# Second product of two expert mixtures turned: stationary weights in three rounded passes

## The chip, the core and the metric

The kernel runs on one core of a Trainium2 chip, as one launch. The metric is the device time of that launch in microseconds (us).

## What is computed

A decoder of four layers on x of 8 x 128 tokens with 128 features, in fp32. Each layer adds an attention (or a state-space block), a cross attention and a feed-forward part to x. Three of the feed-forward parts are mixtures of eight experts of the same size (128 to 512 to 128), all of which are computed for all 1024 tokens, and whose gates pick afterwards. Layer 1 (GELU) and layer 3 (ReLU, sigmoid gates) are the two "later mixtures" of this document:

```python
# layer 1: top_p is zero but for two experts per token
h = jax.nn.gelu(jnp.einsum('bsd,edh->bseh', x, w1) + b1, approximate=False)
expert_out = jnp.einsum('bseh,ehd->bsed', h, w2) + b2
sel = jnp.take_along_axis(expert_out, top_i[..., None], axis=2)
return (top_p[..., None] * sel).sum(axis=2)
# layer 3: weights = probs * (probs > 0.5)
h = jax.nn.relu(jnp.einsum('td,edh->eth', x_flat, W1) + b1[:, None, :])
expert_out = jnp.einsum('eth,ehd->etd', h, W2) + b2[:, None, :]
combined = jnp.einsum('te,etd->td', weights, expert_out)
```

## The kernel before

The code writes every engine's queue out by hand, with semaphores between them; no scheduler decides anything. x stays in SBUF as `k.x` (128 tokens of a sequence on the partitions, 8 sequences, 128 features) for the whole program. PSUM is one tensor of eight banks, `k.ps` (the name "banks" in rows); SBUF names in rows are `keep`, `work` and `rounded` (the last typed for rounded fp32).

`Experts` is a mixture. Its work is cut into 16 items n, each an expert e and a half h of the tokens (512 tokens). The order (`self.order`) is (0,0), (1,0), (0,1), (1,1), then (e,0), (e,1) for e = 2 to 5 as items 4 to 11, then (6,0), (7,0), (6,1), (7,1) as items 12 to 15.

For each item:
- `layer1` (TensorE, L899): the first product, turned: weights stationary, 512 tokens moving. Four chunks c of 128 hidden features, each in banks 0 to 3, as three passes in rounded fp32: w1 high x x high, w1 low x x high, w1 high x x low. 12 matmuls of 512 columns.
- `hidden` (ScalarE, L978): bias and activation of each chunk out of its bank into `k.hT[n % 2]`, 128x512 each.
- `layer2` (TensorE, L922): the second product in plain fp32, with the hidden features of 128 tokens stationary and w2 moving: 4 token blocks x 4 chunks = 16 matmuls, which the trace shows as 32 records since each fp32 one is two passes. The result has tokens on the partitions, in bank 4 + n % 2.
- `add` (VectorE, L1071): four operations, one per token block, that multiply the result by the gate of that token and expert (a number per partition) and add it to `k.x`.

TensorE's queue has `layer1` of item n+1 ahead of `layer2` of item n, so ScalarE's work lies beside the first product. ScalarE may start item n when `layer2` of n-2 is done; TensorE's `layer2` waits until the sums of n-2 have left the bank.

VectorE also splits w1 of experts 2 to 7 into high and low part (`split_w1` and `split`, a cast at L1039 and a subtraction at L1040), at item 1, 2, 4, 6, 8 and 10. GpSimd does this for experts 0 and 1 ahead of the mixture, and in the mixture has only the power of the following norm (L150). SyncE's queue (`sync`, L813 and L816) loads w1 and w2 of an expert, 256 KB each, into two buffers each: w1 when the split of expert e-2 is done, w2 when the last product of expert e-2 is done.

The gates `k.w` are turned once on TensorE (`turn_weights`) into `k.wT_small` (64 rows, token block and expert, by 128 tokens), from which `biases` makes the sum of the expert biases. After item 13 all of half 0 is in x, and the next norm's statistics follow on VectorE; after item 15 half 1. In the last item of layer 3's mixture each token block has its own bank and its own signal, and the output goes out block by block.

## Time and profile before

| | |
|---|---|
| Time before, two runs | 992.68 and 1004.95 us, median 998.81 |
| The profiled execution | 990.32 us |
| Its span, first to last instruction | 988.5 us |
| Granted TensorE clock, mean | 1.000 |
| Busy: TensorE, VectorE, ScalarE, GpSimd | 930.4, 607.8, 489.3, 347.3 us |

The profiled execution is one run with the hardware profiler; its span lies 1.8 us below its own time. It is 8.5 us below the median of the two runs. Busy times are shares of that one span. A busy matmul row says that the engine had work in flight, and the ends of matmuls are modelled, so the distance from start to start tells more than a duration. Lines are those of the kernel before.

### The profile page before, as it was taken

Reading aid. Unit: us, or ns where it says so; the run is one execution under the profiler, and the core shown is the slowest. Engines: PE = TensorE matmul, PEld = TensorE weight load, DVE = VectorE, ACT = ScalarE, POOL = GpSimd, SP = SyncE. Lnnn points to the kernel's source line nnn. Section 1 sums busy time; section 2 is a strip of 40 time slices with the busy share of each in tenths; the row PEclk is TensorE's granted clock in tenths of the full one; section 3 lists DMA queues with packets and bytes.
Section 4 is the critical chain, followed back from the end, with each engine's and each line's share of the span. In section 5 each row is a group of like instructions: output and inputs, shape, how many; then the busy total and the mean of one; then the engine's idle time right before and its main releaser. Section 6 shows DMA issues by size and latency. Waiting matters only on the chain.

```text
span 988.5 us, 17384 instructions
## 1 busy us (share of the span) xinstructions
PE 930.4 (94%) x6708; PEld 700.3 (71%) x6708; DVE 607.8 (61%) x1289; ACT 489.3 (50%) x1120; POOL 347.3 (35%) x439
## 2 busy tenths in 40 slices
PE   7998999999899899999999998999999998899999
PEld 4656889975575789984433347777767885678998
DVE  7877735378877652230999986544667478854222
ACT  2765434447526554444666634443435557733443
POOL 4852199945236200010466853212120036410000
PEclk9999999999999999999999999999999999999999
DMA  6700011100010011103000001000000000001011
GB/s 127 203 24 13 1 43 44 33 23 1 2 44 1 12 43 44 32 1 128 1 0 0 1 1 44 1 1 1 1 1 1 2 1 2 6 7 44 22 43 33
DMA packets 32180, 25.49 MB, mean 26 GB/s; under 512 B 3612, under 2 KB 28384, under 8 KB 31843
## 3 DMA queue, kind: packets, MB, share of 16 engines
q1 hardware_dynamic: 32099, 24.39, 8.5%
q8 instruction: 54, 0.88, 0.4%
q14 instruction: 27, 0.22, 0.1%
HBM read 23.85 MB, written 0.52 MB: 25 GB/s over the span
## 4 chain that ended last, share of the span: by engine, by line
PE 67%; DVE 21%; issue 6%; POOL 3%; ACT 2%; POOLq 0%; DVEq 0%; ACTq 0%
PE banks L922 20%; PE banks L899 14%; DVE work L1543 5%; DVE banks L1536 4%; PE banks L373 3%; PE banks L364 3%; PE banks L1755 3%; PE banks L1747 3%; DVE work L543 2%; PE banks L396 2%; DVE work L535 2%; PE banks L1769 2%; PE banks L1806 2%; PE banks L1794 2%; PE banks L1737 1%
## 5 line engine op out<-in xcount | busy, mean ns | idle before, releaser
L978 ACT ACTIVATE work<-banks,keep 128x512 f32<-128x512 f32 x236 | 156.9, 688 | 172.5 <-PE banks L899 172.4
L922 PEld LDWEIGHTS banks<-keep,work 128*128 128x128 f32 x1888 | 220.7, 192 | 5.6 <-ACT work L978 0.7
L922 PE MATMUL banks<-keep,work 128*128 128x128 f32 x1888 | 222.7, 275 | 0.6 <-ACT work L978 0.6
L1071 DVE SCALAR_TENSOR_TENSOR keep<-banks,keep 128x128 f32<-128x128 f32 x256 | 72.4, 344 | 176.9 <-PE banks L922 176.1
L899 PE MATMUL banks<-rounded 128*128 128x512 f32 x672 | 171.3, 401 | 2.6 <-ACT work L978 1.2
L899 PEld LDWEIGHTS banks<-rounded 128*128 128x128 f32 x672 | 121.0, 188 | 29.5 <-issue 4.1
L709 ACT ACTIVATE work<-banks,work 128x128 f32<-128x128 f32 (+1 forms) x448 | 121.4, 389 | 29.6 <-DVE work L535 28.5
L150 POOL TENSOR_TENSOR keep<-keep 128x4 f32<-128x4 f32 x26 | 26.7, 1029 | 220.5 <-DVE keep L129 202.4
L1609 POOL TENSOR_TENSOR work<-work,keep 128x1024 f32<-128x1024 f32 x31 | 73.4, 2370 | 62.1 <-DVE work L1543 62.1
L535 DVE TENSOR_REDUCE work<-banks 128x8 f32<-128x1024 f32 (+1 forms) x64 | 68.8, 1077 | 25.8 <-PE banks L364 24.7
L1543 DVE TENSOR_TENSOR_SCAN work<-work,banks 128x1024 f32<-128x1024 f32 x32 | 73.2, 2287 | 1.6 <-ACT work L1507 0.5
L543 DVE COPY work<-banks 128x1024 f32<-128x1024 f32 (+1 forms) x64 | 69.3, 1083 | 4.6 <-PE banks L373 4.5
L373 PE MATMUL banks<-keep,work 128*128 128x128 f32 (+1 forms) x448 | 62.2, 279 | 10.4 <-DVE work L543 10.2
L373 PEld LDWEIGHTS banks<-keep,work 128*128 128x128 f32 (+1 forms) x448 | 47.8, 140 | 29.4 <-issue 26.8
L1427 PE MATMUL banks<-work,keep 128*128 128x512 f32 x128 | 63.7, 619 | 2.8 <-POOL work L1609 2.1
L1670 POOL TENSOR_TENSOR work<-work 128x968 f32<-128x968 f32 x16 | 29.0, 1815 | 103.5 <-DVE work L1858 103.5
L1911 ACT ACTIVATE work<-banks,work 128x121 f32<-128x121 f32 x128 | 34.2, 380 | 50.1 <-PE banks L1780 45.2
L364 PE MATMUL banks<-rounded 32*128 32x512 f32 (+1 forms) x384 | 54.0, 394 | 2.8 <-ACT work L709 2.0
L639 POOL TENSOR_TENSOR rounded<-rounded,keep 128x512 fp32r<-128x512 f32 (+1 forms) x56 | 50.8, 928 | 2.2
L364 PEld LDWEIGHTS banks<-rounded 32*128 32x128 f32 x384 | 28.9, 183 | 23.7 <-issue 19.4
L1427 PEld LDWEIGHTS banks<-work,keep 128*128 128x128 f32 x128 | 21.6, 189 | 31.2 <-issue 25.3
L136 DVE TENSOR_SCALAR keep<-keep 128x128 f32<-128x128 f32 x104 | 31.9, 369 | 13.0 <-POOL keep L150 12.8
(290 smaller groups left out, 1385.7 us busy)
## 6 DMA issues: line engine op xcount, KB each, us to landing
keep<-in_L_ffn_w_dram SPq DMA_DIRECT2D x32, 256.0 KB, 3.1
keep<-in_L_ffn_W_dram SPq DMA_DIRECT2D x16, 256.0 KB, 3.1
keep<-in_L_xattn_Wkv_dram SPq DMA_DIRECT2D x1, 2048.0 KB, 9.2
keep<-in_L_ffn_expert_w_dram SPq DMA_DIRECT2D x8, 128.0 KB, 2.5
keep<-in_L_ffn_expert_w_dram SPq DMA_DIRECT2D x1, 1024.0 KB, 6.6
keep<-in_L_attn_conv_w_dram SPq DMA_DIRECT2D x1, 1024.0 KB, 7.5
keep<-in_ctx_dram SPq DMA_DIRECT2D x1, 960.0 KB, 8.8
keep<-in_x_dram SPq DMA_DIRECT2D x2, 256.0 KB, 3.5
```

Of the source, the lines that this page charges most:

```text
L364: m = pe.matmul(o, q[p][g, :], kb[p][g, 0:self.per, 0:self.T], start=not mask and j == 0, stop=j == 2)
L373: t = pe.transpose(k.ps[0:self.T, PT0 + j // 4, j % 4 * P:(j % 4 + 1) * P], k.pair[s % 2][:, j, 0:self.T], k.ident)
L535: dve.tensor_reduce(dst, src, AX.X, ALU.max, negate=True).then_inc(self.max_ready.sem, 1)
L543: dve.tensor_copy(k.pT[s % 2][0:self.T, :, :].rearrange("t h q -> t (h q)")[:, 0:n], k.ps[0:self.T, PT0:PT0 + 2, :].rearrange("t u n -> t ...
L709: e = act.activation(k.pair[i][:, j, 0:self.T], k.ps[:, 2 * i + j // self.per, at:at + self.T], ACT.Exp, bias=k.nmx[i][:, j:j + 1])
L899: m = pe.matmul(k.ps[:, c, :], w[:, c * P:(c + 1) * P], x[:, h * HALF:(h + 1) * HALF], start=j == 0, stop=j == len(parts) - 1)
L922: m = pe.matmul(k.ps[:, self.bank(n, j), j * P:(j + 1) * P], k.hT[n % 2][:, c, j * P:(j + 1) * P], w2[c], start=c == 0 and self.kind != "d ...
L978: act.activation(k.hT[n % 2][:, c, :], k.ps[:, c, :], self.func, bias=bias, scale=scale)\
L1071: ins = dve.scalar_tensor_tensor(acc[:, t, :], k.ps[:, self.bank(n, j), j * P:(j + 1) * P], k.w[:, 8 * t + e:8 * t + e + 1], acc[:, t, :], ...
L1427: m = pe.matmul(k.ps[:, 4 + h, :], k.ident, k.sC[s % 2][:, h * HALF:(h + 1) * HALF], start=n == 0, stop=n == self.N - 1)
L1543: dve.tensor_tensor_scan(k.s[s % 2], k.dA[s % 2].rearrange("p b t -> p (b t)"), dbu, 0.0, ALU.mult, ALU.add).then_inc(self.scanned.sem, 1)
L1609: pool.tensor_tensor(k.sC[s % 2], k.s[s % 2], k.cb[s % 2], ALU.mult).then_inc(self.sc_ready.sem, 1)
```

## The change

For the experts 2 to 6 of the two later mixtures ("across": items 4 to 12 without a gap, and item 14, ten in each mixture) the second product is turned like the first. The other six items of each mixture, all of the first mixture and all else stay.

- TensorE: `layer2_across` runs, per item, w2 high and w2 low against the high part of the hidden features for the four chunks (8 matmuls), then w2 high against their low part (4), all 128x512 in rounded fp32. The result has features on the partitions and tokens along a row. `turn_sum` transposes the summed result of a half back, four transposes, half 0 after the first product of item 14, half 1 in the middle of item 15's second product.
- VectorE: `highs` rounds the hidden features of item n+1 in two casts of 128x1024, ahead of the sums of item n. `split_w2` splits w2 of experts 2 to 6 (cast and subtraction). `add_across` multiplies the bank by the gates spread over all partitions, then adds that to a running sum in SBUF. `fold` adds the turned-back sum to x.
- GpSimd: `lows` subtracts high from hidden, two operations of 128x1024 an item.
- SyncE: `store_gates` writes the turned gates to DRAM and waits for it, `spread_gate` reads one row of 512 gates onto all 128 partitions, ten times, four buffers. w2 of expert e now waits for the split of w2 of e-2 where e-2 is across.
- The gates are turned ahead of the second product of item 2 instead of behind it. Semaphores and SBUF regions of earlier stages are used again for all this.

```diff
+        self.across = range(2, 7) if kind in ("gelu", "gate") else ()
...
         for e in range(2, 8):
+            if e == 4 and self.across:
+                self.store_gates(sp)
+                for n in range(4, 8):
+                    self.spread_gate(sp, n)
             sp.wait_ge(*self.w1_split[e % 2].upto(e // 2))
             self.load_w1(sp, w1[e], e)
-            sp.wait_ge(*self.o_done.upto(self.last_of(e - 2) + 1))
+            if e - 2 in self.across:
+                sp.wait_ge(*self.w2_split[e % 2].upto((e - 2) // 2))
+            else:
+                sp.wait_ge(*self.o_done.upto(self.last_of(e - 2) + 1))
             self.load_w2(sp, w2[e], e)
+            if e >= 4 and self.across:
+                for n in {4: (8, 9), 5: (10, 11), 6: (12,), 7: (14,)}[e]:
+                    self.spread_gate(sp, n)
...
+            if self.across and n == 2:
+                self.turn_weights(pe)
+            if self.across and n == 13:
+                self.turn_sum(pe, 0)
+            if self.crosses(n):
+                self.layer2_across(pe, n)
+            elif self.kind != "dense":
                 self.layer2(pe, n)
-            if self.b2 and n == 2:
+            if self.b2 and not self.across and n == 2:
                 self.turn_weights(pe)
...
+    def layer2_across(self, pe, n):
+        k = self.k
+        p, i = self.order[n][0] % 2, self.place(n)
+        pe.wait_ge(*self.acc_done.upto(n - 1))
+        pe.wait_ge(*self.w2_split[p].upto(self.order[n][0] // 2))
+        for c in range(4):
+            if c % 2 == 0:
+                pe.wait_ge(*self.high_ready.upto(2 * i + c // 2 + 1))
+            pe.matmul(k.ps[:, 4 + n % 2, :], k.w2_high[p][:, c, :], k.h_high[n % 2][:, c, :], start=c == 0, stop=False)
+            pe.matmul(k.ps[:, 4 + n % 2, :], k.w2_low[p][:, c, :], k.h_high[n % 2][:, c, :], start=False, stop=False)
+        for c in range(4):
+            if c % 2 == 0:
+                pe.wait_ge(*self.low_ready.upto(2 * i + c // 2 + 1))
+            m = pe.matmul(k.ps[:, 4 + n % 2, :], k.w2_high[p][:, c, :], k.h_low[(2 * i + c // 2) % 3][:, c % 2, :], start=False, stop=c == 3)
+        m.then_inc(self.o_done.sem, 1)
...
         for n in range(self.items):
...
+            if self.crosses(n + 1):
+                self.highs(dve, n + 1)
+            if self.across and n in self.last:
+                self.fold(dve, self.last.index(n))
+            if self.crosses(n):
+                self.add_across(dve, n)
+            elif n or self.kind != "bit":
                 self.add(dve, n, k.x)
...
+            for e in self.across:
+                if n == self.last_of(e - 2):
+                    self.split_w2(dve, c, e)
...
+    def highs(self, dve, n):
+        k = self.k
+        for c in (0, 2):
+            dve.wait_ge(*self.h_ready.upto(4 * n + c + 2))
+            if n >= 2:
+                dve.wait_ge(*self.o_done.upto(n - 1))
+            dve.tensor_copy(k.h_high[n % 2][:, c:c + 2, :], k.hT[n % 2][:, c:c + 2, :]).then_inc(self.high_ready.sem, 1)
+    def lows(self, pool):
+        k = self.k
+        for n in range(self.items):
+            if self.crosses(n):
+                i = self.place(n)
+                before = [m for m in range(n) if self.crosses(m)]
+                for c in (0, 2):
+                    if i >= (1 if c else 2):
+                        pool.wait_ge(*self.o_done.upto(before[i - 1 if c else i - 2] + 1))
+                    pool.wait_ge(*self.high_ready.upto(2 * i + c // 2 + 1))
+                    pool.tensor_tensor(k.h_low[(2 * i + c // 2) % 3], k.hT[n % 2][:, c:c + 2, :],
+                                       k.h_high[n % 2][:, c:c + 2, :].bitcast(F32), ALU.subtract).then_inc(self.low_ready.sem, 1)
+    def split_w2(self, dve, chain, e):
+        k, p = self.k, e % 2
+        dve.wait_ge(*self.w2_loaded[p].upto(16 * (e // 2 + 1)))
+        chain.link(dve.tensor_copy(k.w2_high[p], k.w2[p]))
+        dve.tensor_tensor(k.w2_low[p], k.w2[p], k.w2_high[p].bitcast(F32), ALU.subtract).then_inc(self.w2_split[p].sem, 1)
+    def add_across(self, dve, n):
+        k, c = self.k, self.k.dchain
+        h, i = self.order[n][1], self.place(n)
+        total = k.sum_wide[:, h * HALF:(h + 1) * HALF]
+        dve.wait_ge(*self.o_done.upto(n + 1))
+        dve.wait_ge(*self.gate_in[i % 4].upto(16 * (i // 4 + 1)))
...
+        dve.tensor_tensor(total if first else k.gated, k.ps[:, 4 + n % 2, :], k.gate_wide[i % 4], ALU.mult)\
+            .then_inc(self.acc_done.sem, 1)
+        dve.wait_ge(*self.acc_done.upto(n + 1))
+        if not first:
+            ins = dve.tensor_tensor(total, total, k.gated, ALU.add)
...
             l1_cross.pool(pool, n7, l1_ffn)
+            l1_ffn.lows(pool)
             n8.pool(pool)
```

In this diff `first` is true for the first across item of a half, whose product starts the sum.

VectorE's order in layer 1's mixture from item 8's split of w1 on. Before, a split (L1039, L1040) stands behind every second item's sums (L1071, four an item):

```order
L1039 CAST rounded<-keep 128x512
L1040 TENSOR_TENSOR rounded<-keep,rounded 128x512
L1071 SCALAR_TENSOR_TENSOR keep<-banks,keep 128x128 x8
L1039 CAST rounded<-keep 128x512
L1040 TENSOR_TENSOR rounded<-keep,rounded 128x512
L1071 SCALAR_TENSOR_TENSOR keep<-banks,keep 128x128 x12
L161 BN_STATS keep<-keep 128x6 x4
```

Now, behind item 8's split, for two items: L1131 is `highs`, L1163 and L1167 the two operations of `add_across`, L1151 and L1152 `split_w2`, L1183 and L1184 `split_w1`:

```order
L1131 CAST work_rounded<-work 128x1024 x2
L1163 TENSOR_TENSOR keep<-banks,keep 128x512
L1167 TENSOR_TENSOR keep<-keep 128x512
L1151 CAST rounded<-keep 128x512
L1152 TENSOR_TENSOR rounded<-keep,rounded 128x512
L1131 CAST work_rounded<-work 128x1024 x2
L1163 TENSOR_TENSOR keep<-banks,keep 128x512
L1167 TENSOR_TENSOR keep<-keep 128x512
L1183 CAST rounded<-keep 128x512
L1184 TENSOR_TENSOR rounded<-keep,rounded 128x512
```

Each item now has a split behind its sums, of w2 or of w1 in turn, and the next item's two casts stand behind that split.

GpSimd's order from the splits ahead of layer 1's mixture to the state-space block behind it. Before:

```order
L1039 CAST rounded<-keep 128x512
L1040 TENSOR_TENSOR rounded<-keep,rounded 128x512
L150 TENSOR_TENSOR keep<-keep 128x4 x3
L1594 MEMSET work 128x8x3
L1596 COPY keep<-keep 128x2x96
```

Now, with L1144 for `lows`:

```order
L1183 CAST rounded<-keep 128x512
L1184 TENSOR_TENSOR rounded<-keep,rounded 128x512
L150 TENSOR_TENSOR keep<-keep 128x4
L1144 TENSOR_TENSOR work_rounded<-work,work_rounded 128x1024 x20
L150 TENSOR_TENSOR keep<-keep 128x4 x2
L1738 MEMSET work 128x8x3
```

All twenty subtractions stand ahead of the two powers of the next norm.

TensorE's end of layer 1's mixture, items 14 and 15. Before, with L182 for the transposes of the next norm:

```order
L899 MATMUL banks<-rounded 128x512 x12
L922 MATMUL banks<-keep,work 128x128 x16
L182 MATMUL banks<-keep 128x128 x4
L922 MATMUL banks<-keep,work 128x128 x16
L2290 MATMUL banks<-keep 128x128 x2
```

Now, L990, L991 and L995 being the passes of `layer2_across` (of the high passes the last pair is shown), L976 the old `layer2` and L1003 `turn_sum`:

```order
L990 MATMUL banks<-work_rounded,rounded 128x512
L991 MATMUL banks<-work_rounded,rounded 128x512
L995 MATMUL banks<-work_rounded,rounded 128x512 x4
L182 MATMUL banks<-keep 128x128 x4
L976 MATMUL banks<-keep,work 128x128 x8
L1003 MATMUL banks<-keep 128x128 x4
L976 MATMUL banks<-keep,work 128x128 x8
L2434 MATMUL banks<-keep 128x128 x2
```

The turn of half 1 stands between the second and the third token block of the last product.

## Rows read from the trace of the kernel before

**Rows 1.** The page, part 1: busy us, share of the span, instructions.

```profile
PE 930.4 (94%) x6708; PEld 700.3 (71%) x6708; DVE 607.8 (61%) x1289; ACT 489.3 (50%) x1120; POOL 347.3 (35%) x439
```

**Rows 2.** The page, part 4: chain that ended last, by line.

```profile
PE banks L922 20%; PE banks L899 14%; DVE work L1543 5%; DVE banks L1536 4%; PE banks L373 3%; PE banks L364 3%; PE banks L1755 3%; PE banks L1747 3%; DVE work L543 2%; PE banks L396 2%; DVE work L535 2%; PE banks L1769 2%; PE banks L1806 2%; PE banks L1794 2%; PE banks L1737 1%
```

**Rows 3.** Stretches: us, busy of PE, PEld, DVE, ACT, POOL, clock; last, PE alone.

```profile
371.20:434.50 63.30, 63.30 (x443) 58.31 (x442) 17.91 (x61) 26.87 (x40) 1.01 (x1) 1.00 0.10 30
920.00:975.94 55.94, 55.94 (x392) 51.58 (x391) 13.61 (x42) 24.19 (x36) 0.00 (x0) 1.00 0.11 34
...
0.00:24.00 24.00, 17.69 (x79) 1.00 0.60 129
```

**Rows 4.** Timeline of TensorE, an item and the start of the next: start, us.

```profile
371.20 3.00 PE L899 MATMUL banks<-rounded 128*128 128x512 f32 x12
374.04 3.73 PE L922 MATMUL banks<-keep,work 128*128 128x128 f32 x32
377.53 3.00 PE L899 MATMUL banks<-rounded 128*128 128x512 f32 x12
```

**Rows 5.** Timeline of VectorE in the same item.

```profile
371.54 1.13 DVE L1071 SCALAR_TENSOR_TENSOR keep<-banks,keep 128x128 f32<-128x128 f32 x4 [5.16 <-PE banks L922]
372.58 0.42 DVE L1039 CAST rounded<-keep 128x512 fp32r<-128x512 f32 x1
373.03 0.69 DVE L1040 TENSOR_TENSOR rounded<-keep,rounded 128x512 fp32r<-128x512 f32 x1
```

**Rows 6.** Timeline of GpSimd at the end of that mixture.

```profile
431.15 1.01 POOL L150 TENSOR_TENSOR keep<-keep 128x4 f32<-128x4 f32 x1 [96.22 <-DVE keep L129]
```

**Rows 7.** Groups by form: GpSimd, then VectorE; busy us, mean ns.

```profile
L1609 POOL TENSOR_TENSOR work<-work,keep 128x1024 f32<-128x1024 f32 x31 | 73.4, 2370 | 62.1 <-DVE work L1543 62.1
...
L1040 POOL TENSOR_TENSOR rounded<-keep,rounded 128x512 fp32r<-128x512 f32 x7 | 8.9, 1271 | 0.6
...
L543 DVE COPY work<-banks 128x1024 f32<-128x1024 f32 x48 | 58.4, 1217 | 4.0 <-PE banks L373 3.9
...
L1022 DVE TENSOR_TENSOR keep<-keep,banks 128x512 f32<-128x512 f32 x6 | 4.1, 687 | 2.5 <-PE banks L879 2.4
...
L644 DVE CAST rounded<-work 128x128 fp32r<-128x128 f32 x4 | 0.9, 227 | 0.2
```

**Rows 8.** Timelines of both: beside each other, and VectorE alone at 751 and 754.

```profile
716.52 2.68 DVE L1238 SCALAR_TENSOR_TENSOR keep<-keep 128x128 f32<-128x128 f32 x4
...
716.68 1.85 POOL L1670 TENSOR_TENSOR work<-work 128x968 f32<-128x968 f32 x1 [7.42 <-DVE work L1858]
...
725.47 1.81 POOL L1670 TENSOR_TENSOR work<-work 128x968 f32<-128x968 f32 x1 [3.65 <-DVE work L1858]
...
725.68 2.45 DVE L136 TENSOR_SCALAR keep<-keep 128x128 f32<-128x128 f32 x4
...
751.04 1.14 DVE L1238 SCALAR_TENSOR_TENSOR keep<-keep 128x128 f32<-128x128 f32 x4
...
754.83 1.12 DVE L136 TENSOR_SCALAR keep<-keep 128x128 f32<-128x128 f32 x4 [1.12 <-POOL keep L150]
...
96.30 0.69 DVE L2204 TENSOR_TENSOR keep<-keep 128x512 f32<-128x512 f32 x1
96.44 1.42 POOL L150 TENSOR_TENSOR keep<-keep 128x4 f32<-128x4 f32 x1 [5.77 <-DVE keep L129]
```

**Rows 9.** Timeline in the state-space block: GpSimd beside VectorE's scan.

```profile
580.48 2.35 POOL L1609 TENSOR_TENSOR work<-work,keep 128x1024 f32<-128x1024 f32 x1 [1.07 <-DVE work L1543]
...
581.56 2.29 DVE L1543 TENSOR_TENSOR_SCAN work<-work,banks 128x1024 f32<-128x1024 f32 x1
```

**Rows 10.** Timeline of TensorE: four fp32 transposes.

```profile
434.55 0.60 PE L182 MATMUL banks<-keep 128*128 128x128 f32 x4
```

**Rows 11.** DMA issues: KB each, median us to landing.

```profile
keep<-in_L_ffn_w_dram SPq DMA_DIRECT2D x32, 256.0 KB, 3.1
...
keep<-in_L_xattn_Wkv_dram SPq DMA_DIRECT2D x1, 2048.0 KB, 9.2
```

More of the change, by code:

```diff
@@ L777, in __init__ @@
             self.b2_done = sig["ff_b2_done"].take(1)
+        if self.across:
+            crossing = sum(e in self.across for e, _ in self.order)
+            self.high_ready = sig["su_idx_ready_or_ff_high_ready"].take(2 * crossing)
+            self.low_ready = sig["su_edges_ready_or_ff_low_ready"].take(2 * crossing)
+            self.w2_split = [sig[("su_pick_ready_or_ff_w2_split0", "su_plug_ready_or_ff_w2_split1")[p]].take(sum(e % 2 == p for e in self.across)) for p in range(2)]
+            self.gates_stored = k.gates_stored.take(16)
+            self.gate_in = [k.gate_in[j].take(16 * ((crossing + 3 - j) // 4)) for j in range(4)]
+            self.sum_turned = sig["su_pick_turned_or_ff_sum_turned"].take(2)
+            self.folded = sig["su_ms_ready_or_ff_folded"].take(2)
         if kind in ("gelu", "gate", "bit"):
@@ L792, in last_of, with crosses, place @@
         return max(self.index(e, h) for h in range(2))
+    def crosses(self, n):
+        return n < self.items and self.order[n][0] in self.across
+    def place(self, n):
+        return sum(self.crosses(m) for m in range(n))
     def sync(self, sp, w1, w2, before=()):
@@ L918, in layer2 @@
         for j in range(4):
+            if self.across and n == self.items - 1 and j == 2:
+                self.turn_sum(pe, 1)
             if self.kind == "dense" and j:
@@ new lines, in split_w2 @@
+    def split_w2(self, dve, chain, e):
[9 more added lines that the diff above has]
+        dve.wait_ge(*self.gate_in[i % 4].upto(16 * (i // 4 + 1)))
+        first = not any(self.crosses(m) and self.order[m][1] == h for m in range(n))
+        last = not any(self.crosses(m) and self.order[m][1] == h for m in range(n + 1, self.items))
+        dve.tensor_tensor(total if first else k.gated, k.ps[:, 4 + n % 2, :], k.gate_wide[i % 4], ALU.mult)\
[3 more added lines that the diff above has]
+            ins = dve.tensor_tensor(total, total, k.gated, ALU.add)
+            if last:
+                ins.then_inc(self.folded.sem, 1)
+            else:
+                c.link(ins)
@@ L1986, in __init__ @@
         self.ctxT_ready = k.sig["other_xnT_ready"].take(4)
[L1987 removed]
+        self.ms_ready = k.sig["su_ms_ready_or_ff_folded"].take(1)
         self.ctxn_ready = k.sig["other_xn_ready"].take(1)
@@ L2429, in decoder @@
         k.wq, k.wkv, k.wout = keep.take(8 * P), keep.take(2, 2048), keep.take(8, D)
+        keep.rewind(at + 18 * P + 9 * 2 * P)
+        beyond = keep.take(2, HALF)
+        k.gate_wide = [beyond[:, 0, :], beyond[:, 1, :], blocks[:, 0, 0:HALF], blocks[:, 0, HALF:TOK]]
         rounded = Arena(ctx.enter_context(nc.sbuf_tensor("rounded", [P, ROUNDED_WORDS], F32R)))
@@ L2436, in decoder @@
         k.fold = rounded.take(32)
+        k.w2_high, k.w2_low = ([rounded.take(4, D) for _ in range(2)] for _ in range(2))
         k.bc, k.bc_low = parts[64:128, 0:TOK], parts[96:128, 0:TOK]
@@ L2480, in decoder @@
         k.bit_up, k.bit_down = work.take(2 * P), work.take(2 * P)
+        work_rounded.rewind(work.at)
+        k.h_high = [work_rounded.take(4, HALF) for _ in range(2)]
+        k.h_low = [work_rounded.take(2, HALF) for _ in range(3)]
+        assert work_rounded.at <= after_attention, (work_rounded.at, after_attention)
+        k.gated = k.xnT[:, 0:HALF]
+        k.sum_wide = k.r[:, :, :].rearrange("p b d -> p (b d)")
         work.rewind(at)
@@ L2886, in _ @@
             n14.power(pool, 1)
+            l3_ffn.lows(pool)
 def kernel(**inputs):
```

64 lines of the change are left out of this document (46 added, 18 removed).

## The prediction

> **What bounds the kernel now.** I read the page first: TensorE is busy 94% of the span [rows 1], and in the chain that ended last the second product of the mixtures (L922) is the largest line, 20% [rows 2]. Then the stretch table, over ten items of the GELU mixture and nearly nine of the gated one: TensorE is busy in every microsecond of both, at a granted clock of 1.00, while in the first VectorE works 17.91 of 63.30 us, ScalarE 26.87 and GpSimd 1.01 [rows 3]. Then the timeline of one item: 12 rounded matmuls of 512 columns begin at 371.20, the 32 weight loads and matmuls of the second product at 374.04, the next item at 377.53 [rows 4]. So an item is 6.33 us, 2.84 for the first product and 3.49 for the second, and both are TensorE's. VectorE spends 1.13 us on an item and, in every second item, 0.42 + 0.69 on a split of w1 [rows 5]. GpSimd does nothing for 96.22 us [rows 6].
>
> **TensorE's part.** Ten items per mixture have their 16 two-pass matmuls replaced by 12 of the very shape and type of the first product, whose 12 take 2.84 us [rows 4]. The item's floor on TensorE falls to 2 x 2.84 = 5.68, 0.65 less; times 20 it is 13.0 us. Each mixture adds two groups of four fp32 transposes, 0.60 us a group [rows 10], 2.4 us in all. If nothing else waited, the gain would be 10.6 us. The transpose of the gates only moves ahead of one product.
>
> **VectorE's and GpSimd's part.** Each of the ten items now needs, beside the activation:
> - two rounding casts 128x1024 from SBUF to SBUF. The trace has none. A 128x512 cast takes 0.42 [rows 5], a 128x128 one 0.23 [rows 7]; the slope gives 0.42 + 512 x 0.19/384 = 0.68. Below, twice 0.42 less a fixed part gives no less than 0.6; above, a 128x1024 copy that reads PSUM takes 1.22 [rows 7]. I take 0.68, as the nearest rows are the same operation in the same memories.
> - two GpSimd subtractions 128x1024. The 128x512 one takes 1.27, a multiplication of 128x1024 takes 2.37 [rows 7]. I take 2.37; the ends are 2.3 and 2.54 (twice 1.27).
> - one multiplication by the spread gates out of PSUM, 0.69 [rows 7], and one addition with both inputs in SBUF, 0.69 [rows 5], in place of four operations of 1.13 together.
> - in seven of the items (n = 4 to 10) one split, of w1 or of w2, 0.42 + 0.69 = 1.11. The w1 splits existed; the w2 splits come in between, so that now every such item has one, where every second had.
>
> By busy time each engine would fit under 5.68: VectorE 2 x 0.68 + 0.69 + 0.69 + 1.11 = 3.85, GpSimd 4.74. The question is whether they may work at the same time.
>
> **They may not, by this trace.** Four VectorE operations with two SBUF inputs take 1.14 us at 751.04, but 2.68 at 716.52, where a GpSimd TENSOR_TENSOR of 1.85 us starts at 716.68. Four one-input SBUF operations take 1.12 at 754.83, but 2.45 at 725.68 beside a GpSimd one of 1.81 at 725.47. The other way round, GpSimd's 128x4 operation takes 1.42 at 96.44 beside a VectorE TENSOR_TENSOR of two SBUF inputs, and 1.01 alone [rows 6, 8]. VectorE loses 1.54 of 1.85 and 1.33 of 1.81 us: GpSimd's time less some 0.3 to 0.5, while GpSimd's own large operation isn't lengthened. A VectorE operation that takes one of its inputs from PSUM isn't touched: the 2.29 us scan and the 2.35 us GpSimd product lie side by side [rows 9]. So the casts, the additions and the splits take turns with GpSimd; the multiplication out of PSUM doesn't.
>
> Time on this shared way for an item with a split: GpSimd 2 x (2.37 - 0.30) = 4.14, casts 1.36, addition 0.69, split 1.11: 7.30 us. That is above 6.33 and TensorE's 5.68 both. Without a split it is 6.19, below 6.33 by 0.14. Buffers can't hide it, since it is a rate: casts wait for the activation, the low parts for the casts, the last four matmuls for the low parts, and VectorE, in order, can't cast item n+1 before the splits behind item n.
>
> In the Trainium skill ("SBUF — State Buffer", section "Who interferes with whom") VectorE and GpSimd share one port pair as an exclusive lock; it is taken by a two-port copy or cast, or by two SBUF inputs against a GpSimd reader, and the second one "fully blocks" until the first ends. The trace agrees on who blocks, and shows some 0.3 us less per GpSimd operation. By the rule's whole-instruction hold the item would be 4.74 + 1.36 + 0.69 + 1.11 = 7.90 and not 7.30; that is the slower rival below.
>
> **The sum for a mixture.** Seven items with a split, 7 x (7.30 - 6.33) = +6.8. Items 11 and 12, 2 x -0.14 = -0.3. Item 14 stands between two items with the old product, so TensorE is the bound there: -0.65. The two turns of the sum are on TensorE: +1.2. The folds and the last four sums follow TensorE as before, 0.1 at most. Together +7.1 us, and +14.2 for both mixtures.
>
> **What is hidden.** The gates: one store, then four spreads of 256 KB ahead of w1 of expert 4. A 256 KB load lands in 3.1 us, 2048 KB in 9.2 [rows 11]. Store and first spread, some 3 us each, are wanted when item 4's product ends, two products and the bias matmuls after the store may start, some 7 us; that is enough by a little. w1 of expert 4 lands perhaps 5 us later than before; its split stands at item 4, its use at item 8. If VectorE waits there it costs 0 to 2 us a mixture, since VectorE is on the path now; I take 0. The waits of the w2 splits of experts 2 and 3 fall on a load issued when the previous product ended; the split of w1 beside them waits for a later load already. Neither is worth anything on the path before item 4. TensorE will stand idle some 1.6 us in an item of 7.3, that is be busy 78%; in the first 24 us, with 17.69 us busy, 74%, the clock is 1.00 as well [rows 3], so I charge nothing.
>
> Against the profiled execution's own 990.3 us: 990.3 + 14.2 = 1004.5. The runs shown are 992.7 and 1005.0 (median 998.8), so the profiled one is at the lower edge; with the middle of the three, 992.7, the sum is 1006.9. I write 1006.
>
> **Rivals.**
> - *TensorE stays the bound (faster).* For it: GpSimd's and VectorE's shared time overlaps by more than 0.3 us an operation; if a GpSimd subtraction held VectorE for no more than 1.3 us, the item would fall to 5.7. Against it: 1.33 and 1.54 us lost beside operations a fifth to a quarter smaller [rows 8]. It gives -10.6, 980 to 988 us. Chance 0.12.
> - *The port is held for whole operations (slower).* Place: the same items; price 7.90 with a split, 6.79 without: 7 x 1.57 + 2 x 0.46 - 0.65 + 1.2 = 12.5, +25 for both, 1015 from the profiled run and 1018 to 1024 from the others. It decides from 7.6 us an item on. A cast that took the copy's 1.22, or one wait of 1 to 2 us for w1 or a gate, would add to it: nine items x 2 x 0.54 x 2 mixtures = 19 us more at the end, 1035 or so. For it: every operation is dependent on the one before on the other engine, so the 0.3 us may be eaten by semaphores. Chance 0.27.
> - *The two cancel (no change).* The lows run while VectorE waits for products anyway, and the item stays near 6.3: within 5 us of before. It needs a GpSimd subtraction to hold VectorE for 1.6 us and not 2.07, which is what 968 elements hold. Chance 0.10.
> - *The clock falls* in the new idle time; then 24 matmuls of an item need twice 5.68 and it is far beyond 1035. Nothing in the profile shows it. Chance 0.01.
> - The forecast, +6 to +21 us: 0.50.
>
> **How the numbers follow.** The forecast's 1006 stands with 0.50; its own range is 997 to 1020. To leave no more than 2 in 10 out, the range must take in the slower rival without its far end, and the upper part of the faster one: 987 to 1027. What a measurement of this kernel can tell from no change is about 2%, 20 us. A gain of over 20 us is above even TensorE's whole 10.6: 0.03 for scatter. A loss over 20 us is most of the slower rival and the top of the forecast: 0.28. Within: 0.69.
>
> **What would show it.** In the profile of the changed kernel: items 5 to 10 some 7.3 us apart on TensorE, with waits ended by GpSimd's low parts, 8.0 for the rival above, 5.7 for the one below. The new GpSimd group about 2.4 us, or longer where a VectorE operation came first. VectorE's casts and additions with means far above 0.68 and 0.69, since they carry the waiting for the port, while the multiplication out of PSUM stays at 0.69. TensorE's twelve new matmuls 2.84 us when not waiting. Busy GpSimd 47 us in each mixture. The prediction is wrong if the casts and additions keep their lone durations, if the new waits on TensorE are ended by a DMA or by VectorE's gates, or if the spacing is even with and without a split.

## The result, and the profile after

The changed kernel takes 1005.4 us in the median, the one before 994.6 over its runs beside it. The ratio of the comparison is 1.0103, with a 95% interval of 1.0081 to 1.0125: slower by one per cent, which is within the 2% called "same". The prediction was 1006, 987 to 1027. A few runs, 3 of the 42 here, lie more than 1.5% above the fastest at a lower granted clock, and the ratios leave them out. The profiled execution of the changed kernel took 1002.81 us with a span of 1000.8.

Part 1 of its page answers to [rows 1], and the two lines of part 4 to [rows 2]:

```profile
PE 923.7 (92%) x6324; PEld 676.0 (68%) x6324; DVE 706.3 (71%) x1309; ACT 488.6 (49%) x1120; POOL 454.1 (45%) x479
PE 56%; DVE 28%; issue 7%; POOL 4%; ACT 2%; DMA 1%; SPq 0%; DVEq 0%; POOLq 0%; ACTq 0%
PE banks L976 13%; PE banks L951 10%; DVE work L1687 5%; DVE banks L1680 4%; PE banks L373 3%; PE banks L364 3%; PE banks L1899 3%; PE banks L1891 3%; DVE work L543 2%; DVE rounded L1183 2%; DVE keep L1167 2%; PE banks L396 2%; DVE work L535 2%; PE banks L1913 2%; PE banks L1950 2%
```

TensorE has less to do than before, and the kernel is longer (L951 is `layer1` and L976 the old `layer2`, L899 and L922 before). Two VectorE lines of the mixtures (L1183, a split's cast; L1167, the addition of the running sum) are now in the chain. The stretch table over the GELU mixture, with a second row from the middle of it (engines in the order of [rows 3], then the clock), shows which engine sets the pace:

```profile
371.00:435.00 64.00, 54.53 (x242) 42.29 (x241) 58.25 (x51) 24.16 (x36) 45.88 (x17) 1.00 0.24 70
390.00:420.00 30.00, 24.47 (x102) 18.42 (x100) 29.59 (x25) 10.72 (x16) 22.96 (x9) 1.00 0.25 64
```

TensorE was busy without a gap in [rows 3]; now it works 24.47 of 30 us and VectorE 29.59. The clock is 1.00. In the table of waits, what TensorE's third pass (L995) waits for is GpSimd's low parts (us in total of both mixtures, times, longest):

```profile
PEld banks L995 <- POOL work_rounded L1144: 25.3, 16, 1.9
PE banks L995 <- POOL work_rounded L1144: 18.3, 16, 1.5
```

In the timeline of TensorE, one stretch from first product to first product: the last two matmuls of the third pass wait 1.44 us for a low part, and the first products start 400.07 - 392.82 = 7.25 us apart.

```profile
392.82 2.89 PE L951 MATMUL banks<-rounded 128*128 128x512 f32 x12
397.42 0.63 PE L995 MATMUL banks<-work_rounded,rounded 128*128 128x512 f32 x2
399.49 0.74 PE L995 MATMUL banks<-work_rounded,rounded 128*128 128x512 f32 x2 [1.44 <-POOL work_rounded L1144]
400.07 2.89 PE L951 MATMUL banks<-rounded 128*128 128x512 f32 x12
```

One item of the steady part, on VectorE and then on GpSimd (start, us, and in brackets the idle time before), answers to [rows 5, 6]:

```profile
393.12 1.29 DVE L1131 CAST work_rounded<-work 128x1024 fp32r<-128x1024 f32 x2
394.32 0.68 DVE L1163 TENSOR_TENSOR keep<-banks,keep 128x512 f32<-128x512 f32 x1
395.04 2.17 DVE L1167 TENSOR_TENSOR keep<-keep 128x512 f32<-128x512 f32 x1
397.25 2.47 DVE L1151 CAST rounded<-keep 128x512 fp32r<-128x512 f32 x1
399.75 0.69 DVE L1152 TENSOR_TENSOR rounded<-keep,rounded 128x512 fp32r<-128x512 f32 x1
400.36 1.29 DVE L1131 CAST work_rounded<-work 128x1024 fp32r<-128x1024 f32 x2
```

```profile
386.69 5.50 POOL L1144 TENSOR_TENSOR work_rounded<-work,work_rounded 128x1024 fp32r<-128x1024 f32 x2 [1.30 <-DVE work_rounded L1131]
393.95 5.49 POOL L1144 TENSOR_TENSOR work_rounded<-work,work_rounded 128x1024 fp32r<-128x1024 f32 x2 [1.76 <-DVE work_rounded L1131]
```

The pitch is 400.36 - 393.12 = 7.24 us. While GpSimd is idle the two casts run unhindered. As soon as it works, the addition takes 2.17 and the split's cast 2.47, where they need 0.69 and 0.42 alone [rows 5]; the multiplication out of PSUM between them keeps 0.68. "Busy" here is in part waiting that the profile counts as work. GpSimd waits too: its two subtractions take 5.49 us here, 2.35 and 2.40 each where they stand alone at the end of the mixture.

**Where the 12.3 us of the two spans went.** TensorE runs the first product of item n+1 and then the second one of item n; call that stretch item n. From start to start of the first products the items 4 to 13 took 5.66, 6.59, 6.55, 6.81, 7.25, 7.24, 7.25, 7.74, 6.77 and 6.69 us (item 13 has the old product and the first turn of the sum). Before, each was 6.33. Together they are 68.55 in the GELU mixture and 68.58 in the gated one, against 63.28 in both before. What follows, item 14 and the last product, took 10.07 for 10.42 in the GELU mixture. In the gated one TensorE is done 0.35 us sooner too, but the program ends 12.53 us after item 13 in both kernels. So the change costs 4.9 and 5.3 us, together 10.2, which is 1.03% of 994.6, as the ratio has it. The other 2 us of this one execution lie in unchanged code ahead of the mixture, at a lower clock:

```profile
300.00:360.00 60.00, 55.14 (x462) 42.10 (x461) 40.98 (x118) 34.99 (x85) 19.35 (x39) 0.94 0.02 6
330.00:335.00 5.00, 4.50 (x22) 3.56 (x15) 3.42 (x14) 2.85 (x4) 1.17 (x2) 0.50 0.08 30
```

Before, the same 60 us stand at 1.00.

### The profile page after: what moved, and what is told of

It is laid out like the page before. It is cut to its first block, busy times and chain, and to the rows that moved or that the text cites. A ratio compares the mean times of both kernels' runs of the same rounds, so it can differ in the third digit from the quotient of the medians.

```text
span 1000.8 us, 16779 instructions
## 1 busy us (share of the span) xinstructions
PE 923.7 (92%) x6324; PEld 676.0 (68%) x6324; DVE 706.3 (71%) x1309; ACT 488.6 (49%) x1120; POOL 454.1 (45%) x479
## 3 DMA queue, kind: packets, MB, share of 16 engines
q1 hardware_dynamic: 35123, 29.70, 10.2%
## 4 chain that ended last, share of the span: by engine, by line
PE 56%; DVE 28%; issue 7%; POOL 4%; ACT 2%; DMA 1%; SPq 0%; DVEq 0%; POOLq 0%; ACTq 0%
PE banks L976 13%; PE banks L951 10%; DVE work L1687 5%; DVE banks L1680 4%; PE banks L373 3%; PE banks L364 3%; PE banks L1899 3%; PE banks L1891 3%; DVE work L543 2%; DVE rounded L1183 2%; DVE keep L1167 2%; PE banks L396 2%; DVE work L535 2%; PE banks L1913 2%; PE banks L1950 2%
## 5 line engine op out<-in xcount | busy, mean ns | idle before, releaser
L951 PE MATMUL banks<-rounded 128*128 128x512 f32 x672 | 171.1, 401 | 3.2 <-ACT work L1057 1.2
L976 PE MATMUL banks<-keep,work 128*128 128x128 f32 x1248 | 148.6, 275 | 0.6 <-ACT work L1057 0.6
L976 PEld LDWEIGHTS banks<-keep,work 128*128 128x128 f32 x1248 | 146.2, 192 | 3.9 <-ACT work L1057 0.7
L1144 POOL TENSOR_TENSOR work_rounded<-work,work_rounded 128x1024 fp32r<-128x1024 f32 x40 | 107.2, 2698 | 91.5 <-DVE work_rounded L1131 91.5
L951 PEld LDWEIGHTS banks<-rounded 128*128 128x128 f32 x672 | 123.4, 190 | 32.3 <-issue 5.5
L1215 DVE SCALAR_TENSOR_TENSOR keep<-banks,keep 128x128 f32<-128x128 f32 x176 | 49.7, 344 | 69.7 <-PE banks L976 68.4
L150 POOL TENSOR_TENSOR keep<-keep 128x4 f32<-128x4 f32 x26 | 26.7, 1027 | 125.3 <-DVE keep L129 107.2
L373 PE MATMUL banks<-keep,work 128*128 128x128 f32 (+1 forms) x448 | 62.2, 279 | 10.4 <-DVE work L543 10.2
L995 PE MATMUL banks<-work_rounded,rounded 128*128 128x512 f32 x80 | 26.2, 416 | 18.3 <-POOL work_rounded L1144 18.3
```

The lines of the kernel that those rows point to most:

```text
L373: t = pe.transpose(k.ps[0:self.T, PT0 + j // 4, j % 4 * P:(j % 4 + 1) * P], k.pair[s % 2][:, j, 0:self.T], k.ident)
L951: m = pe.matmul(k.ps[:, c, :], w[:, c * P:(c + 1) * P], x[:, h * HALF:(h + 1) * HALF], start=j == 0, stop=j == len(parts) - 1)
L976: m = pe.matmul(k.ps[:, self.bank(n, j), j * P:(j + 1) * P], k.hT[n % 2][:, c, j * P:(j + 1) * P], w2[c], start=c == 0 and self.kind != "d ...
L1144: pool.tensor_tensor(k.h_low[(2 * i + c // 2) % 3], k.hT[n % 2][:, c:c + 2, :], k.h_high[n % 2][:, c:c + 2, :].bitcast(F32), ALU.subtract) ...
```

## The experiments

The theory after the result: VectorE's operations with all operands in SBUF and GpSimd's subtractions exclude each other, and that alone costs the time. The rivals: the length of the dependent chain (activation, cast, low part, third pass), the new DMAs, and VectorE's sheer load. The edits are to the changed kernel and leave nothing out unless it is said. "Items 4 to 13" are the ten stretches above, read from the profile (GELU / gated); they don't depend on the clock in the rest of the program. In all runs but e2_act the clock inside them stayed at 1.00 or close to it.

| run | median us | ratio to before, 95% | items 4 to 13, us |
|---|---|---|---|
| before | 994.6 | 1 | 63.28 / 63.28 |
| the change | 1005.4 | 1.0103 [1.0081, 1.0125] | 68.55 / 68.58 |
| e1_psum | 994.67 | 1.0018 [0.9996, 1.004] | 64.68 / 64.53 |
| e2_act | 994.45 | 0.9992 [0.9963, 1.002] | 64.19 / 64.43 |
| e3_both | 980.08 | 0.9875 [0.9824, 0.9927] | 57.85 / 57.87 |
| e4_nolow | 980.12 | 0.9857 [0.983, 0.9883] | 56.77 / 56.77 |
| e5_dvelow | 982.59 | 0.9886 [0.9864, 0.9909] | 57.54 / 57.45 |
| e6_gates | 1002.15 | 1.0088 [1.0062, 1.0115] | 68.79 / 68.86 |
| e7_act_four | 981.95 | 0.9893 [0.9863, 0.9923] | 58.15 / 58.15 |
| e8_both_four | 981.07 | 0.9894 [0.986, 0.9928] | 56.76 / 56.77 |
| e9_act_dve | 978.52 | 0.984 [0.9799, 0.9882] | 56.77 / 56.77 |
| e10_four | 999.96 | 1.0058 [1.0032, 1.0085] | 66.98 / 67.14 |

### One operand moved to PSUM (e1_psum)

```diff
-dve.tensor_tensor(total if first else k.gated, k.ps[:, 4 + n % 2, :], ..., ALU.mult)
+gated = k.ps[:, 6 + h, :]
+dve.tensor_tensor(total if first else gated, k.ps[:, 4 + n % 2, :], ..., ALU.mult)
-    ins = dve.tensor_tensor(total, total, k.gated, ALU.add)
+    ins = dve.tensor_tensor(total, total, gated, ALU.add)
```

> The changed kernel, with the product with the gates written to PSUM (bank 6 or 7) instead of SBUF, so that the addition behind it reads one input from PSUM. Same operations, same order, same lone durations. Theory (VectorE and GpSimd take turns on a shared way to SBUF, and the sum of their times sets the item): the addition of 0.69 us leaves the way, the item with a split falls from 7.25 to about 6.56, the addition itself from 2.18 us to 0.69, and the whole by 7 to 10 us against the changed kernel, to about the time before. Rival (the chain of dependent operations, or VectorE's own queue, sets the item): nothing changes, within 2 us of the changed kernel, since every operation and every wait is still there.

Measured: 8.4 us under the changed kernel by the ratios, 7.9 by the items; and the same item now, on VectorE:

```profile
393.98 1.28 DVE L1131 CAST work_rounded<-work 128x1024 fp32r<-128x1024 f32 x2
395.19 0.69 DVE L1164 TENSOR_TENSOR banks<-banks,keep 128x512 f32<-128x512 f32 x1
395.91 0.69 DVE L1168 TENSOR_TENSOR keep<-keep,banks 128x512 f32<-128x512 f32 x1
396.63 1.18 DVE L1151 CAST rounded<-keep 128x512 fp32r<-128x512 f32 x1
397.85 2.75 DVE L1152 TENSOR_TENSOR rounded<-keep,rounded 128x512 fp32r<-128x512 f32 x1
400.52 1.28 DVE L1131 CAST work_rounded<-work 128x1024 fp32r<-128x1024 f32 x2
```

The addition has the same length of work and now lies under GpSimd's first subtraction at 0.69; the waiting has moved to the split behind it. The item is 6.54. Neither VectorE's work nor the chain of cast, low part and third pass was shortened, so neither of those rivals alone sets the pace.

### The casts on ScalarE (e2_act), and both edits (e3_both)

```diff
 act.activation(k.hT[n % 2][:, c, :], ...).then_inc(self.h_ready.sem, 1)
+if self.crosses(n) and c % 2:
+    act.wait_ge(*self.h_ready.upto(self.nf * n + c + 1))
+    act.activation(k.h_high[n % 2][:, c-1:c+1, :], k.hT[n % 2][:, c-1:c+1, :], ACT.Copy)\
+        .then_inc(self.high_ready.sem, 1)
...
-if self.crosses(n + 1):
-    self.highs(dve, n + 1)
```

> The changed kernel, with the two rounding casts of an item made by ScalarE behind its activations instead of by VectorE. Theory: 1.36 us of casts leave the shared way, the item with a split falls from 7.25 to about 5.9, ScalarE's work rises to about 4.8 us an item and stays hidden, and the whole falls by 14 to 18 us against the changed kernel, 4 to 8 us below before. Rival of a chain (cast, then subtraction, then the last matmuls): the chain has the same length, with ScalarE's cast longer than VectorE's, so 0 to 5 us slower than the changed kernel.

> Both edits: casts on ScalarE, product with the gates in PSUM. Theory: the shared way holds 4.14 + 1.11 = 5.25 us an item, below TensorE's 5.68, so TensorE is the bound again with no wait for GpSimd's low parts: 20 to 22 us below the changed kernel, 10 to 11 below before. If the two edits don't add (another wait appears at 5.9 or so), only 14 to 18 below the changed kernel.

e3_both came as expected: 22.7 us under the changed kernel by the ratios and 21.4 by the items, where 20 to 22 were expected. e2_act fell short: 11 us by the ratios and 8.5 by the items, not 14 to 18. TensorE never waited for a low part, although the chain has the same steps and its cast is longer (1.06 us on ScalarE for 0.77); so the chain is out as a rival. Items 4 to 9 went by at 5.55 to 5.65, and then came 6.9, 10.0 and 7.2. In the first two TensorE waited 1.18 and 4.20 us for splits of w1: VectorE had fallen behind. The third is the clock's. TensorE had been idle for 4.20 us, and then the granted clock was 0.51 from 418 to 420 us, its lower level (1.2 of 2.4 GHz), and 0.64 on average over the next 2 us; the first product took 4.40 us from start to start and not 2.76.

```profile
417.64 4.57 PE L951 MATMUL banks<-rounded 128*128 128x512 f32 x12 [4.20 <-issue]
```

In the gated mixture item 12 took 7.74, with the clock at 0.50 from 968 to 974. That is 1.65 and 2.19 us over 5.55, together 3.8 us of the shortfall. VectorE's rows, and GpSimd's:

```profile
398.67 0.69 DVE L1154 TENSOR_TENSOR rounded<-keep,rounded 128x512 fp32r<-128x512 f32 x1
399.28 0.68 DVE L1165 TENSOR_TENSOR keep<-banks,keep 128x512 f32<-128x512 f32 x1
400.00 2.18 DVE L1169 TENSOR_TENSOR keep<-keep 128x512 f32<-128x512 f32 x1
402.21 2.52 DVE L1185 CAST rounded<-keep 128x512 fp32r<-128x512 f32 x1
404.76 2.76 DVE L1186 TENSOR_TENSOR rounded<-keep,rounded 128x512 fp32r<-128x512 f32 x1
407.44 0.68 DVE L1165 TENSOR_TENSOR keep<-banks,keep 128x512 f32<-128x512 f32 x1
```

```profile
398.69 11.10 POOL L1146 TENSOR_TENSOR work_rounded<-work,work_rounded 128x1024 fp32r<-128x1024 f32 x4 [0.34 <-ACT work_rounded L1061]
```

In this stretch GpSimd's next inputs are always ready, and its four subtractions follow each other at 11.10 / 4 = 2.78 us. Against each stands exactly one all-SBUF operation of VectorE, of 2.18, 2.52, 2.76 and, behind the last row shown, 2.17, whether its own work is 0.42 or 0.69. VectorE has three such operations in an item and gets two turns for them. By the sum of times such an item would be 2 x 2.07 + 0.69 + 1.11 = 5.94; from 399.28 to 407.44 it took 8.16. (Where GpSimd had a gap VectorE caught up: the item before took 6.27, the one behind 4.00.) This is what my expectation missed, and it made a new theory: the two engines alternate, operation by operation, when both have work.

### Cost without the subtractions, and without GpSimd (e4_nolow, e5_dvelow)

e4_nolow leaves out the low parts: the third pass reads `h_high` again, with its four matmuls.

> The changed kernel without GpSimd's subtractions: the third pass multiplies the high part once more in place of the low part, so the low part of the hidden features is left out of the result. Everything else, VectorE's casts, splits and sums too, is as in the changed kernel. Theory: with GpSimd gone from the shared way VectorE's 3.85 us lie beside TensorE's 5.68, casts and additions take their lone 0.69 us, and the whole is 20 to 22 us below the changed kernel, about 10 to 11 below before. Rival (VectorE's longer queue by itself, or the gate transfers, hold TensorE): at least half of the 10 us over before stays.

980.12 us, 24.5 under the changed kernel by the ratios and 23.6 by the items, above the 20 to 22 expected; items 5 to 12 at TensorE's 5.55, and the lone durations of VectorE in the groups by form (busy, mean ns of one, idle before):

```profile
L1129 DVE CAST work_rounded<-work 128x1024 fp32r<-128x1024 f32 x40 | 27.1, 691 | 7.2 <-ACT work L1055 7.1
L1165 DVE TENSOR_TENSOR keep<-keep 128x512 f32<-128x512 f32 x16 | 11.1, 692 | 0.5
L1150 DVE TENSOR_TENSOR rounded<-keep,rounded 128x512 fp32r<-128x512 f32 x10 | 6.9, 693 | 0.3
```

In the changed kernel the last two groups have means of 1806 and 1521. So the rest of the change is worth a gain of 14 us, and the subtractions beside VectorE take some 24 back. This run alone doesn't tell the exclusion from the chain, since the third pass waits for no low part any more.

e5_dvelow keeps the low parts and gives them to the engine that was already the bound (`lows_of` is one subtraction of `lows`, with the same waits, for the first or the second pair of chunks):

```diff
 if self.crosses(n + 1):
     self.highs(dve, n + 1)
+    self.lows_of(dve, n + 1, 0)
...
     self.add(dve, n, k.x)
+if self.crosses(n + 1):
+    self.lows_of(dve, n + 1, 2)
...
-l1_ffn.lows(pool)
-l3_ffn.lows(pool)
```

> VectorE makes the low parts itself: the first pair behind the casts of the item, the second behind the addition of the item before, both after the same waits; GpSimd has nothing in the mixtures. Nothing of the computation is left out. If the loss comes from VectorE and GpSimd taking turns, no operation has to wait for the other engine any more: casts 0.69, additions 0.69, splits 1.12, low parts some 1.4 us each, so VectorE works 1.38 + 2.8 + 0.69 + 0.69 + 1.12 = some 6.7 us in an item with a split and 5.6 without. The items then stand 6.6 to 6.7 us apart with a split (7.25 in the changed kernel), 5 to 8 us a mixture less than the changed kernel without counting the first ones; as a whole 6 to 11 us faster than the changed kernel, although VectorE has more work and GpSimd none. If the loss is the length of the chain cast, low part, third pass, or sheer VectorE load (the rival), the item gets longer than 7.25 us by up to the 2.8 us that VectorE takes over, and the kernel is 10 to 40 us slower than the changed one.

Measured: 21.6 us under the changed kernel, about twice the upper end of the 6 to 11 expected. The direction was right and the size wrong: a subtraction takes VectorE 1.22 us, not the 1.4 assumed, the item 5.99 on VectorE from cast to cast, not 6.7, and the lead that VectorE has hides the 0.44 by which that exceeds 5.55 until item 11, the only one that came late (6.25).

```profile
L1143 DVE TENSOR_TENSOR work_rounded<-work,work_rounded 128x1024 fp32r<-128x1024 f32 x40 | 48.8, 1221 | 0.5
```

This is the strongest test against "VectorE is overloaded": VectorE got 2.4 us more work an item and the kernel took 2.1% less time. (The chain got shorter in time, as a low part takes 1.22 and not 2.7 us; it is e2_act that rules the chain out.)

### The gates' transfers (e6_gates)

> Only the first four gate rows of each mixture are spread, and later items use them again, so the sums carry wrong gates; six spreads of 256 KB a mixture are left out, and with them every wait for a gate after the fourth item. Theory of the shared way: no change against the changed kernel, within 1.5 us, items 7.25 us apart as before. Rival that the spreads matter (they hold up the loads of w1 and w2 or VectorE's multiplications): 2 us or more faster.

By ratios 1.5 us under the changed kernel, inside both intervals; in the profile the ten items take 68.79 and 68.86, no less than with the spreads. So the six later transfers of a mixture cost nothing on the path. The store and the first four spreads stay in this run; for them stands that from the first product of item 2 to that of item 5 the changed kernel takes 21.44 us (345.77 to 367.21) and the one before 21.52 (343.34 to 364.86), and that item 4 took 5.66.

### Smaller subtractions (e7_act_four, e8_both_four, e10_four)

```diff
-pool.tensor_tensor(k.h_low[...], k.hT[n % 2][:, c:c + 2, :], ...)
+for d in (c, c + 1):
+    pool.tensor_tensor(k.h_low[...][:, d % 2, :], k.hT[n % 2][:, d, :], ...)
```

In each, TensorE waits chunk by chunk. The first is on top of e2_act, the second on top of e3_both, the third on the changed kernel alone.

> The casts are ScalarE's as in the run with the casts there, and GpSimd makes the low parts in four operations of 128x512 per item, not two of 128x1024, TensorE waiting for each. Nothing of the computation is left out, but GpSimd's own work grows: 4 x 1.27 for 2 x 2.37 us. If the two engines alternate operation by operation (VectorE gets one operation on the shared way after each one of GpSimd), VectorE has four turns an item instead of two, no backlog of splits arises, the late w1 splits vanish, and it is 6 to 10 us faster than the version with two operations, at 985 to 989. If only the sum of their times on the shared way counts, or if GpSimd has priority, it is the same within 2 us, or slower.

> Casts on ScalarE, product with the gates kept in PSUM, and four low parts of 128x512 an item. Nothing of the computation is left out. In the version with both edits only the split of w1 for the last expert came late, about 1 us a mixture. If alternation operation by operation caused that, it goes: 1 to 3 us faster than that version, 977 to 979, every item at TensorE's 5.55 us. If the sum of the times counts, no change, or slower by what the smaller operations add.

> The changed kernel, with the low parts of an item in four GpSimd operations of 128x512, not two of 128x1024, and nothing else. Nothing of the computation is left out. In the changed kernel GpSimd waits for the casts in every item, so VectorE has turns enough and the sum of times on the shared way sets the pace: 4 x (1.27 - 0.3) + 1.36 + 0.69 + 1.11 = 7.04 us for an item with a split against 7.25, 1 to 4 us faster in all, 1001 to 1004. If finer operations help by themselves (as much as they did with the casts on ScalarE, 12 us), the item falls to 6.2 us or less and the kernel to 990 to 994.

e7_act_four: 9.8 us below e2_act by the ratios, 12.3 by the items, more than the 6 to 10 expected, although GpSimd's own work grew. Of the 12.3 us some 3.7 are e2_act's low clock in item 12, which went with the long wait. Its timeline of VectorE, and GpSimd's:

```profile
393.54 1.63 DVE L1169 TENSOR_TENSOR keep<-keep 128x512 f32<-128x512 f32 x1
395.20 1.41 DVE L1185 CAST rounded<-keep 128x512 fp32r<-128x512 f32 x1
396.64 1.67 DVE L1186 TENSOR_TENSOR rounded<-keep,rounded 128x512 fp32r<-128x512 f32 x1
```

```profile
385.33 15.84 POOL L1146 TENSOR_TENSOR work_rounded<-work,work_rounded 128x512 fp32r<-128x512 f32 x10
```

Again one for one, now at 15.84 / 10 = 1.58 us a turn: three turns and a multiplication, 5.5 us, nearly fit into TensorE's 5.55. Now it is GpSimd that falls behind, since four turns are more than 5.55: item 10 came 1.0 late, with the last matmul of its third pass waiting 0.68 us for a low part, and item 11 came 0.3 late, with the last split of w1 ending at 410.48 and the first product that needs it starting at 410.58. Alternation is shown by this pair. By the sum of times VectorE's item would have gone from 5.94 to 4 x 0.97 + 0.69 + 1.11 = 5.68; the two profiles have 8.16, where GpSimd had no gap, and 5.5.

e8_both_four: all items at TensorE's pace (56.76), 1.1 us a mixture less than e3_both, as the theory has it. The whole time missed its expectation of 977 to 979: the medians are 981.07 and 980.08 and the intervals of the ratios overlap, so only the items of the profile show the gain.

e10_four: items of 7.12 (7.04 expected from the sum of times), 4.5 us faster by the ratios and 3.0 in the items of the profile, where 1 to 4 were expected. The likely reason why it is so little, which no run tests by itself: in the changed kernel GpSimd waits for the casts in each item, so VectorE isn't short of turns and finer ones help little.

### No GpSimd and no casts on VectorE (e9_act_dve)

This joins the ScalarE casts of e2_act with the VectorE low parts of e5_dvelow.

> ScalarE makes the casts (1.06 us each), VectorE the low parts (1.22 us each, by the run where VectorE made them), GpSimd nothing in the mixtures. Nothing of the computation is left out. VectorE then has 2 x 1.22 + 0.69 + 0.69 + 1.12 = 4.94 us in an item with a split, under TensorE's 5.55, where it had 6.0 with the casts and one item in seven came late. Every item then stands at TensorE's 5.55 us, a mixture is some 1 us shorter than with casts and low parts both on VectorE, and the kernel is 1 to 3 us faster than that one: 979 to 981, like the version without low parts. If something else than the two engines' turns is still on the path (DMA, the first item's cast), it stays where the others are, 981 to 983.

978.52 us, the lowest median: 1.6% below the kernel before, with an interval of 1.2 to 2.0%, which overlaps those of e3_both and e4_nolow. Items 5 to 12 stand at 5.55 in both mixtures. Over the ten items TensorE is without a gap again while GpSimd does nothing:

```profile
378.00:435.00 57.00, 57.00 (x266) 46.99 (x266) 42.69 (x53) 44.12 (x58) 0.00 (x0) 1.00 0.28 86
```

(Its profiled execution has a span of 989.8, because the clock was 0.66 from 300 to 360 us, in unchanged code.)

## Why the prediction was right, and where its sizes were off

- **TensorE's floor.** Predicted 5.68 an item. The trace has 5.66 for item 4, the one turned item before the last that it still bounds, and 5.55 for the items that nothing delays in e4_nolow and e9_act_dve. The term was 0.1 us too high an item: beside a turned second product the first one takes 2.76 and not 2.84 (407.31 to 410.07).
- **The shared way sets the pace: right.** 7.30 us was predicted for an item with a split; items 8 to 10 took 7.25, with waits ended by GpSimd's low parts. Item 12, with no split ahead of it, took 6.77, so the spacing isn't even. e1_psum, e4_nolow and e5_dvelow each weaken or remove the exclusion in another way, and a matching part of the loss goes each time. The rival of whole-operation holds with 7.90, the TensorE rival with 5.7 and the cancelling one with 6.3 are out.
- **The sum 7 x 0.97 was mis-sized.** I charged the seven splits to items 4 to 10. A split stands on VectorE behind item n's sums and ahead of the casts that item n+2 needs, so it is item n+1 that pays: item 4 was free (-0.67), and items 5 to 11 paid. The first two of VectorE's rounds are 6.55 us, not 7.25 (casts at 372.76, 379.31 and 385.86), since items 4 and 5, the first of their halves, start the running sum and have no addition. Items 5 to 11 came to 49.4 us, +5.1 and not +6.8, with half a microsecond at item 11 for a late split of w1 in it.
- **Items 11 and 12** were costed at 6.19 each, with no split. Item 11 is among the seven above, item 12 took 6.77, +0.4 and not -0.14.
- **Item 14** was costed at -0.65. In the GELU mixture it took 5.63 (435.76 to 441.39) for 6.41 (428.14 to 434.55), -0.8; in the gated one this gain does not reach the end of the program.
- **The turns of the sum** were costed at 0.60 each. From the first transpose to the next product's first matmul they take 432.27 - 431.83 = 0.44. The 0.60 is the row's duration with its modelled end; in the kernel before, too, the next product starts 0.43 behind the four transposes (434.55 and 434.98).
- **The total** is +10.2, not +14.2. That 1006 lies so near the median of 1005.4 is luck: 14.2 is 4.0 too much, the middle run of 992.7 that it was laid on is 1.9 under the median of before, 994.6, and the sum of 1006.9 was written down as 1006. The forecast of +6 to +21 us holds without this luck.
- **The signs in the profile** came in part. The additions do carry the waiting (mean 1806 ns), and so do the splits. The two casts of an item were expected "far above 0.68" as well and have a mean of 771 ns, near the 691 of e4_nolow, since GpSimd waits for them. GpSimd's subtraction was expected at 2.37 us and busy 47 us a mixture; it has a mean of 2.70 and is busy 107.2 in both, 53.6 each, because it waits as well. That its large operation "isn't lengthened", as the rows of before had it, does not hold here.

```profile
L1144 POOL TENSOR_TENSOR work_rounded<-work,work_rounded 128x1024 fp32r<-128x1024 f32 x40 | 107.2, 2698 | 91.5 <-DVE work_rounded L1131 91.5
L1131 DVE CAST work_rounded<-work 128x1024 fp32r<-128x1024 f32 x40 | 29.3, 771 | 2.7 <-ACT work L1057 2.6
L1167 DVE TENSOR_TENSOR keep<-keep 128x512 f32<-128x512 f32 x16 | 28.9, 1806 | 0.6
```

- **The hidden parts** (spreads of the gates, w2 splits of experts 2 and 3) stayed hidden, by e6_gates and by item 4's 5.66. The clock in the mixtures stayed 1.00 with TensorE busy 82% of the time (24.47 of 30). A falling clock, one of the rivals, was seen inside the mixtures in e2_act alone, behind 4.20 us without a matmul.
- **What the 0.3 us a subtraction meant was not as I put it.** I treated the way as a resource of which each engine takes its time. In the changed kernel the casts run while GpSimd waits for them, the multiplication lies under a subtraction, and the two all-SBUF operations behind them wait 1.48 and 2.05 us. The sum comes to the same pace here. In e2_act, where GpSimd had no gap, it doesn't, 8.16 for 5.94, and there the rule by turns is the one that holds.

The Trainium skill ("SBUF — State Buffer", section "Who interferes with whom") has the pair as an exclusive lock, in which the second "fully blocks". By e2_act's rows that is so to within 0.3 us: a 0.42 us cast behind a 2.37 us subtraction takes 2.52 and not 2.79, a 0.69 us subtraction 2.76 and not 3.06. The Trainium skill (same page and section) also says that a VectorE instruction with at most one SBUF input, outside the two-port modes, doesn't contend; the addition of e1_psum, with one input moved to PSUM, agrees: 688 ns against 1806.

## What to carry to other kernels

Before giving GpSimd an elementwise operation to relieve VectorE, compare what VectorE would need for it (here 1.22 us) with what it then loses by waiting (1.5 to 2.1 us for each all-SBUF operation that meets one): the "relief" can cost more than the work. Count the turns too: where both queues are full, VectorE gets one all-SBUF operation per GpSimd operation, however small its own is, so GpSimd's work beside it belongs in small pieces there (12.3 us less in the items of e7_act_four against e2_act, but only 3.0 in e10_four, where GpSimd waits for VectorE anyway), and VectorE's operands in PSUM where there is a free bank. And a cost per item is followed through the queue: an operation behind item n's sums delays item n+1, and the first item of each half has one operation less.

## What was not expected of the hardware

- The alternation, one for one: turns of 2.78 us with subtractions of 128x1024 (2.35 to 2.40 alone) and 1.58 with 128x512 (1.27 alone). What decides it stays open beyond these rows.
- A subtraction of 128x1024 takes VectorE 1.22 us and GpSimd 2.35 to 2.40 alone. A rounding cast of 128x1024 takes ScalarE 1.06 and VectorE 0.69.
- Writing to PSUM and reading it back costs VectorE nothing here: 0.69 us for the multiplication and the addition, as in SBUF.
- TensorE's granted clock fell to its lower level (0.50, 1.2 of 2.4 GHz) for some microseconds ahead of the GELU mixture in several executions, in code that no kernel here changed, and not in others. In the changed kernel's profile TensorE was busy 0.42 of the 2 us from 326, and the clock was 0.79 from 328 and 0.50 from 330 to 336; in the kernel before it was busy 0.48 of the same 2 us, and the clock stayed 1.00. The changed kernel's runs follow the mean clock: 1000.4 us at 1.0, 1002.9 at 0.997, 1014 at 0.978. What sets it off stays open.
